# GpSimd lowers the tokens and the first key weights ahead of clearing the first query and key tiles

## The chip, the cores and the metric

The kernel runs on all eight NeuronCores of one Trainium2 chip, one program with the same instructions on each core and other tokens. The time is that of the slowest core, in microseconds of device time. A difference of about 1% (4.6 us) is what a measurement of this kernel can tell from no change.

## What is computed

A layer of latent attention and, behind it, two layers of windowed attention with a gated feed-forward part, on 2 sequences of 1024 tokens of 128 channels, in float32. Cut to what the change touches:

```
x  = x + latent_attention(layernorm(x))
x  = x + two_layers(layernorm(x))

latent_attention(y):
  nq  = rms(y @ w_cq);  ckv = rms(y @ w_ckv)
  q   = [nq @ w_dq_nope, rope(nq @ w_dq_rope)]          16 heads of 96
  k1  = [ckv @ w_dk_nope, rope(y @ w_krope) / 16]        branch 1: latent keys
  kw  = [y @ w_wink, rope]                               branch 3: keys of their own weights
  out = g0 * attn(q, k1, v1) + g1 * attn(q, 32 selected keys) + g2 * attn(q, kw, vw)
```

## The kernel before, in words

Each core owns up to 384 of the queries (three tiles of 128) and computes keys for all 1024 slots of its sequence. The first stage of the program, `latent_attention`, is driven by one table of steps, `ORDER` (line 88). Every engine walks the same list and issues only its part of each step, so the position of a step in the table sets its position in the queue of every engine that has a part in it. Between engines there are semaphores alone. A number behind a colon names one of three pairs of PSUM banks, which the steps use in turn.

The steps that matter here, in the order of the work:

- `st.u`: VectorE takes mean and variance of four token tiles (BN_STATS, BN_AGGR, L820 and L823), and adds epsilon (`var`, L825). `rv.u`: ScalarE makes the inverse root. `nm.u`: VectorE normalizes the four tiles (`y`, L829).
- `tx.u`: TensorE transposes the four tiles, ScalarE writes them to `yT` and, rounded to the matmul's format, to `yTh`. `yl.u`: GpSimd subtracts the two (`yTl`, L749). So a matmul of full precision becomes three of the rounded format; "lowers" in the title means this low part.
- `la.0`, `la.1`: the latent projections. `ss`, `kr`, `zq`, `zk`, `cn`, `dg` on VectorE: norms, rotation of the shared key, diagonal blocks. `mk.0` on VectorE: two casts, of the causal mask and of the identity, into the rounded format (L842 and L844).
- `wh.u`: ScalarE rounds a quarter of the key weights (`wkh`, L625). `wl.u`: GpSimd makes their low part (`wkl`, L744).
- `qA.0`, `qB.0`, `kA.0`, `kB.0`, `kC.0`: projections of the first four heads on TensorE, with VectorE multiplying by cosine and sine (L887 and L888 for `qA`, L911 and L912 for `kA`). `ab.0` (L398) is a small product of two weights. `ql.0` (L897) is VectorE's low part of the queries.
- `cq.u`: GpSimd clears rows 96 to 127 of the query tile `qp[u]` (L767) and sets two rows of it to one (L769). `cp.u`: it clears rows 96 to 127 of the key tile `kp[u]` (L757).
- `fl.u`: a matmul of no use to the result, which fills TensorE's time. `mx.*`: products whose row maxima VectorE reduces (L443, L938). `S.*`, `W.*`: scores, exponentials and weighted sums.

What waits for the clearing: SyncE's copies into `qp[0]` (step `qp.0`) wait for `qp_cleared`, its copy of two key rows (`rw.0`) waits for `kp_cleared`, and the first row of maxima (`mt.0`) waits for `rows_set`.

Of the kernel before, what the change touches and what calls it, by code (L numbers as in the profile page):

```python
# [85 lines left out]


ORDER = """
st.0 st.1 rv.0 rv.1 nm.0 cp.0 nm.1 cq.0 yl.0 yl.1 ss.0 kr.0 zq.0 kr.1 zk.0 wl.0 wl.1 dg.0 cn.0 dg.1 tx.0:2 tx.1:0 la.0:1 qp.0 mk.0 la.1:2 sq.0 wl.2
rr.0 wt.0 nq.0:0 qA.0:0 qt.0 wh.0 kp.0 wh.1 kA.0:1 kc.0:2 ab.0:2 st.2 ql.0 qh.0 kB.0:1 wh.2 wl.3 cp.1 qB.0:0 fl.0 fl.1 wh.3 qBl.0 kt.0 st.3 kh.0 kl.0  # L90
kC.0:2 kCl.0 fl.2 nm.2 nm.3 kp.1 rv.2 rv.3 rw.0 fl.3 fl.4 fl.5 v.0:0 v.1:1 rw.1 fl.6 fl.7 fl.8 fl.9 ynT.0:1 fl.10 kd.0 mx.0.0.0.0:2 cq.1 mx.0.1.0.0:1
mx.0.0.0.2:0 imp.0:2 ac.0 mx.0.1.0.1:0 mx.0.0.0.1:2 fl.11 mx.0.1.0.2:0 mx.0.0.1.1:1 mx.0.0.1.0:2 fl.12 mx.0.0.1.2:0 mx.0.1.1.0:2 mx.0.1.1.1:1
# [97 lines left out]
def latent_attention(nc, ins, K, E, late, ps, S, R, later):  # L190
    with ExitStack() as ctx:
        def sb(name, shape, dt=F32):
# [18 lines left out]
        kH1, kL1, kp, qp = K["kH1"], K["kL1"], K["kp"], K["qp"]  # L211
# [5 lines left out]
        gate, one1, top, hot, selT = (late[n] for n in ("gate", "one1", "top", "hot", "selT"))  # L217
        y, yT, wk, wwinv, wqn, wdk, wdv, wqnT, wdk_diag, cosn, causal, zqn, zk, sqk, sqq, ra, rb, kx1 = (E[n] for n in (
            "y", "yT", "wk", "wwinv", "wqn", "wdk", "wdv", "wqnT", "wdk_diag", "cosn", "causal", "zqn", "zk", "sqk", "sqq", "ra", "rb", "kx1"))
# [23 lines left out]
        def seen(i):  # L243

            return max(P * i - Q0, SKIP)

        def wait_filled(eng, *step):
            k, n = PLACE[step]
            eng.wait_ge(full[k], n + 1)
            return k  # L250

        def wait_read(eng, *step):
            k, n = PLACE[step]
            eng.wait_ge(free[k], n + 1)

        def nth(p, i, e):

            return 2 * (KT * p + i) + e
# [472 lines left out]
        @block.gpsimd  # L731
        def _(pool):

            for tile in (wdk_diag, late["diag"]):
                pool.memset(tile[:], 0.0).then_inc(R("diag_zero"), 1)
            pool.memset(late["one1"][:], 1.0).then_inc(R("one1"), 1)
            for step in STEPS:
                op, u = step[0], step[1]
                if op == "wl":
                    pool.wait_ge(S("rows_set"), 1)  # L740
                    pool.wait_ge(R("wkh"), u + 1)
                    src = wk[:, 4 * QK * u:4 * QK * (u + 1)].rearrange("c (r n m) -> c n r m", r=4, n=3)
                    hi, lo = (K[n][:, u].rearrange("c n (r m) -> c n r m", r=4) for n in ("wkh", "wkl"))
                    pool.tensor_tensor(lo, src, hi.bitcast(F32), ALU.subtract).then_inc(R("wkl"), 1)  # L744
                elif op == "yl":
                    pool.wait_ge(S("rows_set"), 1)
                    wait_read(pool, "tx", u)
                    keys = slice(BANK * u, BANK * (u + 1))
                    pool.tensor_tensor(K["yTl"][:, keys], yT[:, keys], K["yTh"][:, keys].bitcast(F32), ALU.subtract).then_inc(R("yTl"), 1)  # L749
                elif op == "cp":  # L750
                    if u == 1:
                        pool.wait_ge(R("wkl"), QUADS)
                        pool.wait_ge(R("kL1"), 2)
                        pool.wait_ge(R("masks"), 2)
                    else:
                        pool.wait_ge(R("one1"), 1)
                    pool.memset(kp[u][QK:].bitcast(F32), 0.0).then_inc(S("kp_cleared"), 1)  # L757
                elif op == "cq":
                    if u == 1:
                        pool.wait_ge(R("y_ready"), NT)  # L760
                        pool.wait_ge(R("weightsT"), 1)
                        pool.wait_ge(R("yTl"), 2)
                        wait_filled(pool, "la", 1)
                        for n in range(KT // 2):
                            wait_filled(pool, "v", n)
                    pool.wait_ge(S("kp_cleared"), u + 1)
                    pool.memset(qp[u][QK:].bitcast(F32), 0.0).then_inc(S("qp_cleared"), 1)  # L767
                    pool.wait_ge(S("qp_cleared"), u + 1)
                    pool.memset(qp[u][QK:QK + 2, :, :, HI, :].rearrange("r e a q -> r (e a) q").bitcast(F32), 1.0).then_inc(S("rows_set"), 1)  # L769
                elif op == "S":  # L770
                    i, e = step[2:]
                    b = u % 2
                    wait_read(pool, *step)
                    tile, lo = prs[:, nth(u, i, e) % NPR], seen(i)
                    if P * i >= Q0:

                        at = P * i - Q0
                        d = tile[:, :, lo:at + P]
                        n = 2 * (QT * u + i - Q0 // P) + e + 1
                        pool.affine_select(out=d, in_=d, pattern=[[0, 2], [1, at + P - lo]], compare_op=ALU.is_ge, fill=0.0, base=lo - at,  # L780
                                           channel_multiplier=-1).then_inc(S("masked"), 1)
                        pool.wait_ge(S("masked"), n)
                    if i == 1:
                        if u >= 2:
                            wait_filled(pool, "den", u - 2)
                        elif u == 1:
                            pool.wait_ge(S("k2_kept"), 1)
                        else:
                            wait_filled(pool, "imp", 0)
                            wait_filled(pool, "gate", 0)  # L790
                            for c in range(2):
                                wait_read(pool, "la", c)
                            pool.wait_ge(S("rows_set"), 2)
                        pool.tensor_tensor(psum[b][:, e, :, lo:], prs[:, nth(u, 0, e) % NPR, :, lo:], tile[:, :, lo:], ALU.add).then_inc(S(f"summed{e}"), 1)  # L794
                    elif i:
                        pool.wait_ge(S(f"summed{e}"), (KT - 1) * u + i - 1)
                        pool.tensor_tensor(psum[b][:, e, :, lo:], psum[b][:, e, :, lo:], tile[:, :, lo:], ALU.add).then_inc(S(f"summed{e}"), 1)  # L797
# [904 lines left out]
```

## Time and profile before

| | us |
|---|---|
| median of 3 runs | 456.5 |
| lowest and highest | 454.42, 457.09 |
| the profiled execution | 454.48 |
| its span, slowest core (core 3) | 452.8 |
| spans of the eight cores | 447.0 to 452.8 |
| busy: TensorE, VectorE, GpSimd, ScalarE | 88%, 69%, 55%, 48% |

The profiled execution is 2.0 us below the median, and 1.7 us of it lie outside the span of its slowest core. The profile shows one execution; its times count from the start of the span. A row gives start and duration of an instruction or of some equal ones in a row, and in brackets how long the engine was idle before it and who ended that.

### The profile page before, as it was taken

What the parts mean: (1) busy time and instruction counts of PE and PEld (TensorE: products, weight loads), DVE (VectorE), ACT (ScalarE), POOL (GpSimd) and SP (SyncE); (2) the same over time, 40 slices, a digit from 0 to 9 for tenths busy, and PEclk for the clock granted to TensorE, in tenths of its full rate; (3) what the DMA queues carried; (4) which work ended last, traced back from release to release, by engine and by line L of the source; (5) the groups of instructions that cost most, each with busy time, mean ns of one, the idle gap of its engine ahead of it and who ended that gap; (6) DMA issues with size and microseconds to landing.
All of it is one profiled execution on the core that took longest, in us unless ns stands there. A gap on an engine that the chain in (4) does not pass through costs nothing. (4 is left out here: it accounts for less than half of the span.)

```text
span 452.8 us, 7802 instructions; the slowest of 8 cores (447.0 to 452.8 us)
## 1 busy us (share of the span) xinstructions
PE 397.2 (88%) x2541; PEld 289.6 (64%) x2541; DVE 314.2 (69%) x785; ACT 218.0 (48%) x461; POOL 249.8 (55%) x228
## 2 busy tenths in 40 slices
PE   1689899899999999999899799999996777988696
PEld 1566567687676678686667577776864345864395
DVE  7589999967759777558678828166011598769884
ACT  2345043412653354553334452543642479868954
POOL 7220334971099198399177866788995773024010
PEclk9889999967999999999999999999999599999999
DMA  7956933000383700473700380470651020000200
GB/s 168 231 154 139 207 78 71 1 1 1 78 168 81 165 1 0 102 146 76 158 13 1 69 176 1 97 151 3 177 175 22 1 59 1 0 2 0 60 2 17
DMA packets 23319, 34.60 MB, mean 76 GB/s; under 512 B 9820, under 2 KB 16326, under 8 KB 21616
## 3 DMA queue, kind: packets, MB, share of 16 engines
q1 hardware_dynamic: 23136, 34.04, 33.9%
q8 instruction: 21, 0.34, 0.3%
q14 instruction: 18, 0.15, 0.1%
q10 hardware_dynamic: 144, 0.07, 0.1%
HBM read 10.44 MB, written 0.20 MB: 23 GB/s over the span
## 5 line engine op out<-in xcount | busy, mean ns | idle before, releaser
L797 POOL TENSOR_TENSOR psum<-psum,prs 128x712 f32<-128x712 f32 (+2 forms) x96 | 143.9, 1512 | 15.1 <-ACT prs L685 11.1
L685 ACT ACTIVATE prs<-ps 128x712 f32<-128x712 f32 (+2 forms) x128 | 89.1, 697 | 117.4 <-PE ps L466 103.3
L940 DVE TENSOR_REDUCE parts<-ps 128x1 f32<-128x640 f32 (+2 forms) x84 | 80.2, 955 | 35.8 <-PE ps L443 35.4
L794 POOL TENSOR_TENSOR psum<-prs 128x712 f32<-128x712 f32 x16 | 28.2, 1775 | 57.6 <-ACT prs L685 41.6
L464 PE MATMUL ps<-qp,kH 128*128 128x356 f32 (+1 forms) x128 | 46.5, 363 | 5.1 <-ACT prs L685 2.2
L488 PE MATMUL ps<-prs,cN 128*32 128x356 f32 (+2 forms) x256 | 44.2, 445 | 3.0 <-POOL prs L780 3.0
L488 PE MATMUL ps<-prs,V 128*32 128x356 f32 (+2 forms) x256 | 44.1, 446 | 0.0
L466 PE MATMUL ps<-qp,kH 128*128 128x356 f32 (+1 forms) x128 | 40.7, 318 | 0.0
L465 PE MATMUL ps<-qp,kL 128*128 128x356 f32 (+1 forms) x128 | 40.6, 318 | 0.0
L464 PE MATMUL ps<-qp,kp 128*128 128x356 f32 (+1 forms) x128 | 40.6, 317 | 0.0
L466 PE MATMUL ps<-qp,kp 128*128 128x356 f32 (+1 forms) x128 | 40.5, 316 | 0.0
L465 PE MATMUL ps<-qp,kp 128*128 128x356 f32 (+1 forms) x128 | 40.5, 316 | 0.0
L464 PEld LDWEIGHTS ps<-qp,kH 128*128 128x128 f32 x128 | 24.4, 190 | 22.9 <-ACT prs L685 9.8
L780 POOL TENSOR_SCALAR_AFFINE_SELECT prs<-prs 128x256 f32<-128x256 f32 (+1 forms) x48 | 23.7, 494 | 13.5 <-ACT prs L685 13.3
L954 DVE TENSOR_TENSOR tO<-ps,tO 128x356 f32<-128x356 f32 x8 | 4.2, 525 | 34.5 <-ACT tO L693 34.0
L488 PEld LDWEIGHTS ps<-prs,cN 128*32 128x32 f32 x256 | 12.1, 110 | 22.4 <-issue 19.1
L465 PEld LDWEIGHTS ps<-qp,kL 128*128 128x128 f32 x128 | 24.6, 192 | 0.9
L1391 POOL TENSOR_TENSOR f_turned<-f_turned,f_sines 128x512 f32<-128x512 f32 x12 | 16.0, 1339 | 16.4 <-DVE f_sines L1438 16.4
L466 PEld LDWEIGHTS ps<-qp,kH 128*128 128x128 f32 x128 | 24.5, 191 | 0.0
L942 DVE CUSTOM_DVE_ANT_0 ps<-ps,causalr 128x128 f32<-128x128 f32 x84 | 24.3, 290 | 0.1
L464 PEld LDWEIGHTS ps<-qp,kp 128*128 128x128 f32 x128 | 24.4, 190 | 0.0
L465 PEld LDWEIGHTS ps<-qp,kp 128*128 128x128 f32 x128 | 24.3, 190 | 0.0
(270 smaller groups left out, 931.0 us busy)
## 6 DMA issues: line engine op xcount, KB each, us to landing
kp<-ks SPq DMA_DIRECT2D x48, 256.0 KB, 4.8
qp<-qs SPq DMA_DIRECT2D x32, 192.0 KB, 3.1
qp<-qs SPq DMA_DIRECT2D x32, 96.0 KB, 3.0
wqkv<-in_w_qkv SPq DMA_DIRECT2D x1, 1536.0 KB
f_vO<-f_vN SPq DMA_DIRECT2D x10, 128.0 KB, 2.3
x<-in_x SPq DMA_DIRECT2D x4, 256.0 KB, 6.2
cs<-in_cos_slots SPq DMA_DIRECT2D x4, 256.0 KB, 8.3
wselk<-in_w_selk SPq DMA_DIRECT2D x1, 768.0 KB, 4.5
```

The costliest lines, as they stand in the source:

```text
L464: pe.matmul(o, kh, ql, start=True, stop=False)
L465: pe.matmul(o, kl, qh, start=False, stop=False)
L466: mm = pe.matmul(o, kh, qh, start=False, stop=True)
L488: mm = pe.matmul(ps[row:row + 32, OUT, lo:NQ], lhsT, prs[:, nth(u, i, e) % NPR, a, lo:], start=(i == 0), stop=(i == KT - 1))
L685: act.activation(prs[:, n % NPR, :, lo:], pair(k)[:, :, lo:NQ], ACT.Exp).then_inc(free[k], 1)
L780: pool.affine_select(out=d, in_=d, pattern=[[0, 2], [1, at + P - lo]], compare_op=ALU.is_ge, fill=0.0, base=lo - at, channel_multiplier=-1 ...
L794: pool.tensor_tensor(psum[b][:, e, :, lo:], prs[:, nth(u, 0, e) % NPR, :, lo:], tile[:, :, lo:], ALU.add).then_inc(S(f"summed{e}"), 1)
L797: pool.tensor_tensor(psum[b][:, e, :, lo:], psum[b][:, e, :, lo:], tile[:, :, lo:], ALU.add).then_inc(S(f"summed{e}"), 1)
L940: dve.tensor_reduce(parts[:, n, j, 0:1], scores[:, 0:2 * w - P], AX.X, ALU.max).then_inc(S("open_keys"), 1)
L942: dve.tensor_tensor_reduce(own, own, K["causalr"][:, P:].bitcast(F32), 1.0, -3.0e38, ALU.add, ALU.max, parts[:, n, j, 1:2]).then_inc(free[ ...
L954: dve.tensor_tensor(tO[u % 2][:, SKIP:], ps[:, OUT, SKIP:NQ], tO[u % 2][:, SKIP:], ALU.mult).then_inc(S("out_read"), 1)
L1391: pool.tensor_tensor(turned[i][t][:], turned[i][t][:], sines[i][t][:], ALU.add).then_inc(S(f"turned_{op[1]}"), 1)
```

## The change

GpSimd's part of the first 30 steps of the table is put in another order, and its waits are changed to fit. Before, it clears the key tile `kp[0]`, then the query tile `qp[0]`, then makes `yTl` and all quarters of `wkl`. Now it makes `yTl` and the first quarter of `wkl`, then clears `qp[0]`, then `kp[0]`, and then goes on with `wkl`. `yl` waits for no clearing any more, `cq.0` waits for the first quarter of `wkl`, `cp.0` for `cq.0`, and `wl.1` to `wl.3` for `cp.0`.

```diff
 ORDER = """
-st.0 st.1 rv.0 rv.1 nm.0 cp.0 nm.1 cq.0 yl.0 yl.1 ss.0 kr.0 zq.0 kr.1 zk.0 wl.0 wl.1 dg.0 cn.0 dg.1 tx.0:2 ...
+st.0 st.1 rv.0 rv.1 nm.0 yl.0 nm.1 yl.1 wl.0 cq.0 ss.0 kr.0 zq.0 kr.1 zk.0 cp.0 wl.1 dg.0 cn.0 dg.1 tx.0:2 ...
...
                 if op == "wl":
-                    pool.wait_ge(S("rows_set"), 1)
+                    if u:
+                        pool.wait_ge(S("kp_cleared"), 1)
                     pool.wait_ge(R("wkh"), u + 1)
...
                 elif op == "yl":
-                    pool.wait_ge(S("rows_set"), 1)
                     wait_read(pool, "tx", u)
...
                     else:
-                        pool.wait_ge(R("one1"), 1)
+                        pool.wait_ge(S("rows_set"), 1)
                     pool.memset(kp[u][QK:].bitcast(F32), 0.0).then_inc(S("kp_cleared"), 1)
...
-                    pool.wait_ge(S("kp_cleared"), u + 1)
+                        pool.wait_ge(S("kp_cleared"), 2)
+                    else:
+                        pool.wait_ge(R("wkl"), 1)
                     pool.memset(qp[u][QK:].bitcast(F32), 0.0).then_inc(S("qp_cleared"), 1)
```

GpSimd's queue at the start of the program, before. `one` is a column of ones, `kp` and `qp` are the key and query tiles, `wkl` the low part of the key weights.

```order
6 L735 MEMSET wdk_diag 128x512
7 L735 MEMSET diag 128x512
8 L736 MEMSET one 128x1
9 L757 MEMSET kp 32x4096
10 L767 MEMSET qp 32x3072
11 L769 MEMSET qp 2x4x384
12 L749 ISA
13 L749 TENSOR_TENSOR yTl<-yT,yTh 128x512 x2
14 L744 TENSOR_TENSOR wkl<-wk,wkh 128x384 x4
```

The same place after the change (lines behind L744 are one or two higher than before).

```order
8 L736 MEMSET one 128x1
9 L749 ISA
10 L749 TENSOR_TENSOR yTl<-yT,yTh 128x512 x2
11 L745 TENSOR_TENSOR wkl<-wk,wkh 128x384
12 L769 MEMSET qp 32x3072
13 L771 MEMSET qp 2x4x384
14 L757 MEMSET kp 32x4096
15 L745 TENSOR_TENSOR wkl<-wk,wkh 128x384 x3
```

The three memsets stand behind the first `wkl` and ahead of the other three, where they stood ahead of everything that reads data.

VectorE's queue is the same in both, down to the instruction. This is the part of it, from the changed program, beside which the memsets now stand: the diagonal blocks, the two casts of `mk.0`, `qA.0`, `qt.0` and `kA.0`.

```order
28 L841 COPY diag<-ps 32x4x32 x4
29 L844 CAST causalr<-causal 128x256
30 L846 CAST identr<-ident 128x128
31 L889 TENSOR_TENSOR qs<-ps,cs 128x2x384
32 L890 TENSOR_TENSOR ps<-ps,cs 128x2x384
33 L895 TENSOR_TENSOR qs<-ps,qs 128x384 x2
34 L913 TENSOR_TENSOR ks<-ps,cs 128x1024
35 L914 TENSOR_TENSOR ks<-ps,cs 128x1024
```

Nothing moved here, nor in the queues of TensorE, ScalarE and SyncE; only what GpSimd does at the same time is another.

## Rows read from the trace of the kernel before

**Rows 1.** Spans and mean granted TensorE clock of three cores.

```profile
core 3: 452.8 us, clock 0.962
...
core 5: 450.7 us, clock 0.970
core 6: 451.3 us, clock 0.973
```

**Rows 2.** Timeline of core 3, GpSimd: start, duration, operation, [idle before, releaser].

```profile
1.88 3.51 POOL L757 MEMSET kp<- 32x4096 f32 x1
5.44 2.65 POOL L767 MEMSET qp<- 32x3072 f32 x1
8.15 1.37 POOL L769 MEMSET qp<- 2x1536 f32 x1
...
21.89 0.99 POOL L744 TENSOR_TENSOR wkl<-wk,wkh 128x384 fp32r<-128x384 f32 x1 [7.24 <-ACT wkh L625]
...
32.07 1.30 POOL L744 TENSOR_TENSOR wkl<-wk,wkh 128x384 fp32r<-128x384 f32 x1 [5.97 <-ACT wkh L625]
```

**Rows 3.** Timeline of core 3, VectorE, first 12 us.

```profile
4.78 0.87 DVE L820 BATCH_NORM_STATS2 stats<-x 128x6 f32<-128x128 f32 x4 [1.50 <-DMA x<-in_x]
...
5.97 2.15 DVE L825 TENSOR_SCALAR var<-mv 128x4 f32<-128x4 f32 x1
...
8.60 0.96 DVE L825 TENSOR_SCALAR var<-mv 128x4 f32<-128x4 f32 x1
8.68 2.54 DVE L829 TENSOR_SCALAR y<-x,mv,rstd 128x128 f32<-128x128 f32 x8
```

**Rows 4.** Line 829 of core 3: ns min/median/max; then line 825 on core 7.

```profile
L829 DVE TENSOR_SCALAR y<-x,mv,rstd x8: 327/340/945, 8.7 to 10.9; 128x128 f32<-128x128 f32 x8
...
5.43 2.69 DVE L825 TENSOR_SCALAR var<-mv 128x4 f32<-128x4 f32 x1
```

**Rows 5.** Timeline of core 3, VectorE: the first cast and qA.

```profile
23.51 0.29 DVE L842 CAST causalr<-causal 128x256 fp32r<-128x256 f32 x1
...
24.41 0.96 DVE L887 TENSOR_TENSOR qs<-ps,cs 128x768 f32<-128x768 f32 x1 [0.47 <-PE ps L416]
```

**Rows 6.** Timeline of core 6, GpSimd and VectorE, the same place.

```profile
22.41 1.00 POOL L744 TENSOR_TENSOR wkl<-wk,wkh 128x384 fp32r<-128x384 f32 x1 [0.63 <-ACT wkh L625]
22.42 1.14 DVE L842 CAST causalr<-causal 128x256 fp32r<-128x256 f32 x1
```

**Rows 7.** Timeline of core 3 near 256 us, VectorE and GpSimd.

```profile
254.95 1.42 DVE L925 TENSOR_TENSOR ks<-ks 128x1024 fp32r<-128x1024 f32 x1
255.38 1.57 POOL L797 TENSOR_TENSOR psum<-psum,prs 128x256 f32<-128x256 f32 x1
256.29 1.74 DVE L925 TENSOR_TENSOR ks<-ks 128x1024 fp32r<-128x1024 f32 x1
```

**Rows 8.** Timeline of core 3, VectorE and TensorE, 28 to 32 us.

```profile
28.35 1.22 DVE L912 TENSOR_TENSOR ks<-ps,cs 128x1024 f32<-128x1024 f32 x1
...
29.04 1.11 PE L398 MATMUL ps<-wdk_diag,wqnT 128*96 128x128 f32 x8 [1.35 <-ACT kx L635]
29.91 0.47 PE L427 MATMUL ps<-yTl,wkh 128*128 128x512 f32 x1
...
31.55 0.96 DVE L897 TENSOR_TENSOR qs<-qs 128x768 fp32r<-128x768 f32 x1 [0.73 <-ACT qs L655]
```

**Rows 9.** Windows of core 3: length, busy PE, PEld, DVE, ACT, POOL, then clock.

```profile
20.00:22.00 2.00, 0.52 (x1) 0.50 (x2) 1.88 (x8) 0.99 (x2) 0.11 (x1) 0.50 0.92 305
...
26.00:28.00 2.00, 1.69 (x11) 1.19 (x9) 1.97 (x4) 0.27 (x1) 0.10 (x1) 0.86 0.33 51
...
36.00:46.00 10.00, 10.00 (x36) 5.73 (x34) 9.78 (x24) 6.53 (x12) 0.08 (x1) 1.00 0.80 170
```

**Rows 10.** Line 443 (first products for maxima) on core 5, then core 6.

```profile
L443 PE MATMUL ps<-kH,qp x48: 332/368/628, 44.2 to 304.1; 96*128 96x384 f32 x16, 96*128 96x512 f32 x16, 96*128 96x448 f32 x16
...
L443 PE MATMUL ps<-kH,qp x48: 334/366/628, 44.7 to 304.7; 96*128 96x384 f32 x16, 96*128 96x512 f32 x16, 96*128 96x448 f32 x16
```

More of the change, by code:

```diff
@@ L88 @@
 ORDER = """
-st.0 st.1 rv.0 rv.1 nm.0 cp.0 nm.1 cq.0 yl.0 yl.1 ss.0 kr.0 zq.0 kr.1 zk.0 wl.0 wl.1 dg.0 cn.0 dg.1 tx.0:2 tx.1:0 la.0:1 qp.0 mk.0 la.1:2 sq.0 wl.2
+st.0 st.1 rv.0 rv.1 nm.0 yl.0 nm.1 yl.1 wl.0 cq.0 ss.0 kr.0 zq.0 kr.1 zk.0 cp.0 wl.1 dg.0 cn.0 dg.1 tx.0:2 tx.1:0 la.0:1 qp.0 mk.0 la.1:2 sq.0 wl.2
 rr.0 wt.0 nq.0:0 qA.0:0 qt.0 wh.0 kp.0 wh.1 kA.0:1 kc.0:2 ab.0:2 st.2 ql.0 qh.0 kB.0:1 wh.2 wl.3 cp.1 qB.0:0 fl.0 fl.1 wh.3 qBl.0 kt.0 st.3 kh.0 kl.0
```

## The prediction

> **What bounds the kernel now.** First the spans of the cores [rows 1]: core 3 ends last at 452.8 us, and two others are within 2.1 us of it, so a shift of one core alone is worth little. Then the timelines of GpSimd and VectorE at the start, side by side, because the change touches nothing but GpSimd's order there. The reader is to see that the start is one chain: tokens land, VectorE takes statistics, ScalarE the root, VectorE normalizes, TensorE transposes, and so on, and that two of VectorE's short instructions in it are far too long [rows 3]. The first `var`, of four elements per partition, takes 2.15 us and ends at 5.97 + 2.15 = 8.12; GpSimd's memset of `qp` runs from 5.44 to 8.09 [rows 2]. The second `var` starts at 8.60 and ends at 9.56, and the first `y` needs 0.945 us instead of 0.33 [rows 4] and ends at 8.68 + 0.94 = 9.62; GpSimd's second memset ends at 8.15 + 1.37 = 9.52. On core 7, where the tokens came 0.54 us earlier, the first `var` starts at 5.43 and still ends at 8.12 [rows 4]. So VectorE waits for GpSimd's memset to end, and the start of the whole kernel hangs on it. BN_STATS does not: four of them take 0.87 us at 4.78, under the memset of `kp` [rows 2, 3].
>
> Behind that, from about 24.4 us on, VectorE has nearly no gaps (9.78 busy of 10 us) and TensorE has none (10.00 of 10) until the row maxima begin near 45 us [rows 9, 10]. What starts these two chains is what a microsecond at the start is worth.
>
> **What the change removes.** Without the memsets the second BN_STATS group starts at 6.05, `var` follows 5.97 - 4.78 = 1.19 us later as in the first group, and `y` 0.08 us behind that, at 7.32; unblocked it takes 0.33 and ends at 7.65, where it ended at 9.62. That is 1.97 us, and everything on the chain moves up by it: transposes, latents, norms. The later `wkh` of quarter 0 moves as well, so the first `wkl` of GpSimd runs from 21.89 - 1.97 = 19.92 to 20.91 [rows 2]. I assume that the loads of these steps have landed by then. Only one wait in this stretch is for a DMA, ScalarE's for quarter 1 of the key weights, and the step behind it in ScalarE's queue waits longer for TensorE than 1.97 us.
>
> **What it adds.** The same three memsets, at their own durations, behind that `wkl`: `qp` from 20.95 for 2.65 us to 23.60, its two rows for 1.37, `kp` for 3.51. In that time stand VectorE's two casts of `mk.0`, due at 23.51 - 1.97 = 21.54 [rows 5]. Do they wait as `var` did? Core 6 of this very execution shows the case: a `wkl` of GpSimd from 22.41 to 23.41, the cast starts 0.01 us later, takes 1.14 us and ends 0.15 behind GpSimd [rows 6]; alone it takes 0.29 [rows 5]. So yes: the first cast ends at 23.60 + 0.15 = 23.75.
>
> The Trainium skill says the same, in its page "SBUF — State Buffer", section "Who interferes with whom": casts, copies and tensor_scalar can take both of VectorE's port pairs, one of which belongs to GpSimd too, and the one that starts first keeps it for its whole instruction. By that rule the change trades one stall for another, and the rows agree (2.15, 1.14 us).
>
> What follows is the choice of this forecast: who goes next, GpSimd with the memset of the two rows, which it asks for 0.06 us after the first has ended (5.44 + 2.65 to 8.15 [rows 2]), or VectorE with its second cast.
>
> - If VectorE goes on, the second cast ends near 23.90 and `qA` starts at 23.93 instead of 24.41: 0.48 us earlier.
> - If GpSimd goes in between, behind the first cast, its 1.37 us end at 23.76 + 1.37 = 25.13, the second cast ends 0.10 later as the first `y` did (9.62 against 9.52), and `qA` starts at 25.25: 0.84 us later than before.
>
> The nearest rows are at 256 us, two VectorE instructions in a row with a waiting one of GpSimd [rows 7]: the first ends at 254.95 + 1.42 = 256.37, GpSimd's, waiting since 255.38, runs next to 256.95, and VectorE's second, issued at 256.29, takes 1.74 us where 1.22 is the rule of that size [rows 8]. GpSimd went in between. Both ends stay in the range; I take the second.
>
> **What a late qA costs.** `kA` ends 29.57 - 24.41 = 5.16 us behind the start of `qA` [rows 5, 8], at 30.41. TensorE's `kB.0` (L427) needs that pair of banks, and started at 29.91, right behind `ab.0`; it now starts at about 30.45, 0.54 us late, and TensorE has no gap from there to the maxima [rows 9]. VectorE's `ql.0` had 0.73 us of idle time before it [rows 8], so its 0.84 becomes 0.11. The end moves by 0.5 us on core 3. Cores 5 and 6 show that such a shift is not made good later: the cast of core 6 was blocked, its first maxima come at 44.7 against 44.2 [rows 10], and it ends at 451.3 against 450.7 [rows 1].
>
> **Edits at no cost, with their cover.** The clearing of `qp` ends at 25.1 and that of `kp` 3.5 us later, at 28.7; the second `wkl` comes behind that, at 29.7 at the latest, and the weights of quarter 1 are used only for the second four heads, behind the maxima. If that cover were gone, its delay would count in full. SyncE's copies into `qp` wait for `ql.0` (31.55 [rows 8]) and later work of VectorE, and its copies of key rows are later still, so no clearing is the last that they wait for. During the memset of `kp` VectorE runs only multiplications out of PSUM and BN_STATS, and the latter is shown to run freely. SyncE and ScalarE's queues are not touched.
>
> **The sum**, against the profiled execution: 454.48 + 0.5 = 455.0 us; the median stands 2.0 us above that execution, so 457.0.
>
> **Rivals.**
>
> *VectorE's second cast goes first.* Then `kA` ends at 29.09, `kB.0` starts up to 0.8 us earlier, and `ql.0` could start at 30.34. But the third `wkl` of GpSimd moves up to 32.07 - 1.97 = 30.10 and runs to 31.12, and `ql.0` may have to wait for it: before, it was GpSimd that waited for `ql.0` (1.30 us against 0.99 [rows 2]). So `ql.0` starts near 31.1, 0.45 us earlier than before, and the time is 456.5 - 0.5 = 456.0. For it: the cast is short and the second directly behind it. Against it: rows 7.
>
> The same section of the Trainium skill has a rule for this collision: a VectorE instruction with two SBUF inputs contends with a GpSimd instruction that reads SBUF, not with one that only writes it. By that rule `ql.0` waits for `wkl`, but would not wait for a memset. The 1.30 us of that `wkl` agree.
>
> *The casts don't collide*, because the first `wkl` or the memset behind it comes later than I think, or the casts earlier. Then `qA` starts at 22.44, `ab.0` ends at 28.2, `kB.0` starts 1.7 us earlier, and the time is 454.8. Against it: the first cast would have to be over before 20.95 and not start at 21.54, 0.9 us off, though cast and `wkl` hang on the same chain. From 456.5 that is 1.7 us less.
>
> *Slower: the clock falls a second time.* TensorE's clock was at its lower level, 1.2 GHz (0.50), in 20 to 22 us, after a stretch in which TensorE had little to do (0.52 busy of 2.0), and came back near 26.6 us (0.86 in 26 to 28) [rows 9], 5 us after dense work had begun at 21.5. In the forecast TensorE's work up to `kC` and `ab.0` is early and `kB.0` late: `ab.0` runs from 27.1 to 28.2, with 1.3 us of idle time before it as now [rows 8], and 2.2 behind it, where there was none. If the clock falls there and comes back after another 5 us of work, 2.4 of these are lost in a stretch without gaps [rows 9]: 457.0 + 2.4 = 459.4 us. It decides from `kB.0` being late, so only in the forecast's own case. Against it: the idle 1.35 us before `ab.0` left the clock alone.
>
> **Chances.** Forecast 0.45 (457.0), second cast first 0.25 (456.0), clock falls again 0.15 (459.4), no collision 0.10 (454.8), something else 0.05. The three cases next to each other and the clock's give the range; with the 1 us or so by which runs of one kernel differ (454.42 to 457.09) it is 454.2 to 459.8. A shift by over 1% would need 451.9 or 461.1, beyond every case: 0.04 and 0.05, the rest 0.91.
>
> **What would show it.** In the changed profile: `var` takes about 0.17 us and the first `y` ends near 7.7 (else the stall at the start was not the memset's). The first cast starts near 21.5 and ends 0.15 us behind the memset of `qp`. The second ends near 23.9 or near 25.2, which decides between the first two cases. `kB.0` starts near 30.4 with an idle gap before it, and the window 30 to 36 us shows the clock at 1.00, or not. The prediction is wrong if the gain at the start survives to the maxima (first product over 1 us earlier than before), or if a change of 1 us there is swamped by what the clock does after 90 us, which I can't foresee.

## The result and the profile after

| | before | after |
|---|---|---|
| median of 20 runs each, us | 455.50 | 457.68 |
| lowest run, us | 453.21 | 455.99 |
| profiled execution, slowest span, us | 452.8 | 456.3 |
| ratio after / before | | 1.0054, 95% interval 1.0038 to 1.0069 |

The changed kernel is slower by half a per cent, about 2.5 us (455.5 x 0.0054; 1.7 to 3.1 by the interval), which is within the 1% that was called no change. The time is 0.7 us above the predicted 457.0, but that is in part luck: the forecast added 0.5 us to a median of 456.5, and the kernel before came out at 455.5 in its 20 runs. The shift itself was five times the one forecast. In some executions the cores of one die run at a lower clock (0.92 where the others have 0.96) and end later; executions that are clearly longer by it are left out of the ratios, and two profiled ones of this kind have no entry under "end" in the table of the experiments. The start shows where the 2.5 us come from, in the order of the chain.

GpSimd on core 3, the answer to [rows 2]: start, duration, operation, [idle before, releaser].

```profile
9.93 2.52 POOL L749 TENSOR_TENSOR yTl<-yT,yTh 128x512 fp32r<-128x512 f32 x2 [8.10 <-ACT yTh L611]
19.70 0.99 POOL L745 TENSOR_TENSOR wkl<-wk,wkh 128x384 fp32r<-128x384 f32 x1 [7.25 <-ACT wkh L625]
20.75 2.65 POOL L769 MEMSET qp<- 32x3072 f32 x1
23.46 1.41 POOL L771 MEMSET qp<- 2x1536 f32 x1
24.92 3.51 POOL L757 MEMSET kp<- 32x4096 f32 x1
28.51 1.01 POOL L745 TENSOR_TENSOR wkl<-wk,wkh 128x384 fp32r<-128x384 f32 x1
```

VectorE on core 3, the answer to [rows 3], [rows 5] and the VectorE rows of [rows 8].

```profile
5.75 0.17 DVE L827 TENSOR_SCALAR var<-mv 128x4 f32<-128x4 f32 x1
...
7.00 0.17 DVE L827 TENSOR_SCALAR var<-mv 128x4 f32<-128x4 f32 x1
7.08 2.14 DVE L831 TENSOR_SCALAR y<-x,mv,rstd 128x128 f32<-128x128 f32 x8
...
21.39 2.16 DVE L844 CAST causalr<-causal 128x256 fp32r<-128x256 f32 x1
23.47 1.48 DVE L846 CAST identr<-ident 128x128 fp32r<-128x128 f32 x1
24.98 0.96 DVE L889 TENSOR_TENSOR qs<-ps,cs 128x768 f32<-128x768 f32 x1
...
28.91 1.22 DVE L914 TENSOR_TENSOR ks<-ps,cs 128x1024 f32<-128x1024 f32 x1
...
31.30 0.95 DVE L899 TENSOR_TENSOR qs<-qs 128x768 fp32r<-128x768 f32 x1
```

The stall at the start is gone (`var` 0.17 for 2.15 us), and two casts are long instead. The first ends at 21.39 + 2.16 = 23.55, 0.15 behind the end of GpSimd's big memset (20.75 + 2.65 = 23.40). The second ends at 24.95, 0.08 behind the memset of the two rows (24.87): GpSimd went in between.

TensorE on core 3, the answer to the TensorE rows of [rows 8].

```profile
26.86 1.11 PE L398 MATMUL ps<-wdk_diag,wqnT 128*96 128x128 f32 x8 [1.35 <-ACT kx L635]
30.18 0.50 PE L427 MATMUL ps<-yTl,wkh 128*128 128x512 f32 x1 [2.21 <-DVE ks L914]
30.52 0.39 PE L428 MATMUL ps<-yTh,wkl 128*128 128x512 f32 x1
...
31.26 0.63 PE L428 MATMUL ps<-yTh,wkl 128*128 128x512 f32 x1
31.68 0.63 PE L429 MATMUL ps<-yTh,wkh 128*128 128x512 f32 x1
```

Windows of core 3, the answer to [rows 9]; columns: length, busy TensorE, granted clock, DMA share, GB/s.

```profile
26.00:28.00 2.00, 1.11 (x8) 1.00 0.99 243
28.00:30.00 2.00, 0.00 (x0) 1.00 0.76 282
30.00:32.00 2.00, 1.82 (x6) 0.79 0.00 0
32.00:34.00 2.00, 2.00 (x4) 0.50 0.00 0
34.00:36.00 2.00, 2.00 (x7) 0.86 0.00 0
```

The same windows of the kernel before, core 3: the clock was at 1.00 from 28 us on.

```profile
28.00:30.00 2.00, 0.96 (x9) 1.00 1.03 213
30.00:32.00 2.00, 2.00 (x10) 1.00 0.85 308
32.00:34.00 2.00, 2.00 (x8) 1.00 0.49 190
```

In the changed kernel `ab.0` (L398) runs early, then TensorE is idle for 2.21 us until `kA` is read out, and about 1 us after `kB.0` has begun the clock falls: the same product of 512 columns takes 0.63 us instead of 0.39. The time lost to the clock is (0.21 + 0.50 + 0.14) x 2 = 1.7 us. The same happens on all eight cores, somewhere between 28 and 36 us: 1.7 us on seven of them and 3.4 on core 7. On core 7 the clock fell at 28.7 us (0.67 on the mean of 28 to 30 us), 0.8 us ahead of `kB.0` (29.49), so 0.4 of its 3.4 us lie in time in which TensorE was idle anyway.

The first products for the maxima, on core 5 and then core 6, the answer to [rows 10].

```profile
L443 PE MATMUL ps<-kH,qp x48: 336/367/628, 47.0 to 309.0; 96*128 96x384 f32 x16, 96*128 96x512 f32 x16, 96*128 96x448 f32 x16
...
L443 PE MATMUL ps<-kH,qp x48: 332/366/632, 47.9 to 308.4; 96*128 96x384 f32 x16, 96*128 96x512 f32 x16, 96*128 96x448 f32 x16
```

They come at 47.0 and 47.9 for 44.2 and 44.7, far more than the 0.5 us of the forecast.

### The profile page after: what moved, and what is told of

The parts are those of the page before. It is cut to its first block and busy times, and to the rows that moved or that the text cites. A ratio compares the mean times of both kernels' runs of the same rounds, so it can differ in the third digit from the quotient of the medians.

```text
span 456.3 us, 7799 instructions; the slowest of 8 cores (452.0 to 456.3 us)
## 1 busy us (share of the span) xinstructions
PE 397.9 (87%) x2541; PEld 289.4 (63%) x2541; DVE 315.7 (69%) x785; ACT 218.1 (48%) x461; POOL 249.6 (55%) x228
## 5 line engine op out<-in xcount | busy, mean ns | idle before, releaser
L464 PEld LDWEIGHTS ps<-qp,kp 128*128 128x128 f32 x128 | 24.5, 191 | 0.0
L466 PEld LDWEIGHTS ps<-qp,kp 128*128 128x128 f32 x128 | 24.5, 191 | 0.0
L465 PEld LDWEIGHTS ps<-qp,kp 128*128 128x128 f32 x128 | 24.5, 191 | 0.0
```

The lines of the kernel that those rows point to most:

```text
L464: pe.matmul(o, kh, ql, start=True, stop=False)
L465: pe.matmul(o, kl, qh, start=False, stop=False)
L466: mm = pe.matmul(o, kh, qh, start=False, stop=True)
```

## The experiments

Fourteen rows in one table, so that each experiment below can refer to it. The ratio is against runs of the kernel before on the same chip at the same time. Each other number is a mean over the eight cores of the one profiled execution: when `kB.0` (its first product on TensorE) starts and how long TensorE was idle just before; the time lost to the clock between 27 and 38 us (the sum over windows of 1 us of 1 minus the granted clock); when the first products for the maxima start (the first of them is on L442, 0.5 us ahead of the L443 that the rows above show); and the end of the core's last instruction.

| kernel | ratio to before, 95% | kB.0 | idle | clock | maxima | end |
|---|---|---|---|---|---|---|
| before | 1 | 29.1 | 0.1 | 0.0 | 44.4 | 450.2 |
| after | 1.0054 [1.0038, 1.0069] | 30.0 | 2.4 | 1.9 | 47.0 | 453.7 |
| after, again | 1.0038 [1.0012, 1.0063] | 29.6 | 2.3 | 2.1 | 46.7 | 453.2 |
| casts first | 1.0037 [1.0003, 1.0071] | 30.6 | 0.0 | 1.1 | 46.1 | 454.0 |
| clearing behind casts | 0.9930 [0.9887, 0.9974] | 27.6 | 0.0 | 0.0 | 42.9 | 449.7 |
| the same, again | 0.9965 [0.9934, 0.9996] | 27.7 | 0.0 | 0.0 | 42.9 | 448.4 |
| fillers in the gap | 1.0022 [0.9981, 1.0064] | 29.9 | 0.4 | 0.0 | 45.3 | 451.6 |
| fillers, again | 1.0037 [1.0002, 1.0073] | 30.1 | 0.5 | 0.0 | 45.4 | |
| keys early, queries late | 0.9930 [0.9897, 0.9963] | 27.2 | 0.0 | 0.0 | 42.5 | 449.3 |
| the same, again | 0.9968 [0.9941, 0.9995] | 27.5 | 0.0 | 0.0 | 42.8 | 448.3 |
| only queries moved | 1.0061 [1.0025, 1.0097] | 29.9 | 2.3 | 1.7 | 46.8 | 453.6 |
| late kB alone | 1.0115 [1.0054, 1.0176] | 30.0 | 2.5 | 2.1 | 47.1 | |
| the same, again | 1.0060 [1.0030, 1.0090] | 30.0 | 2.5 | 2.1 | 47.0 | 454.5 |
| late kB with fillers | 1.0032 [1.0000, 1.0063] | 30.1 | 0.5 | 0.0 | 45.4 | 452.3 |

**Casts first.** In the changed kernel `mk.0` goes ahead of `cn.0` and `tx.0`, out of the memset's way. Two short pieces of one line of the table of steps:

```diff
-... cp.0 wl.1 dg.0 cn.0 dg.1 tx.0:2 tx.1:0 la.0:1 qp.0 mk.0 la.1:2 sq.0 wl.2
+... cp.0 wl.1 dg.0 mk.0 cn.0 dg.1 tx.0:2 tx.1:0 la.0:1 qp.0 la.1:2 sq.0 wl.2
```

> The changed kernel with VectorE's two casts (mk.0) moved ahead of the latents' product and the second diagonal blocks, so that they stand before GpSimd's memset of the query tile begins. Theory 1 (the memset blocks the casts, the late kA leaves TensorE idle, and its clock falls for some 4 us): casts take 0.3 and 0.2 us, qA starts near 22.5 us, no idle gap of 2 us ahead of kB, clock 1.00 from 28 to 36 us, first maxima 1.5 to 2 us earlier than in the kernel before, time 453.8 us where the kernel before takes 455.5 (ratio 0.996). Theory 2 (the casts cost only their own delay of under 1 us, and the other 1.5 to 2 us that the change lost come from the clearing itself or from what the shift does after 90 us): the maxima come earlier too, but the time stays at 456 or above (ratio 1.001 or more).

It missed: the new place is no better. Core 0, GpSimd and then VectorE:

```profile
19.29 1.00 POOL L745 TENSOR_TENSOR wkl<-wk,wkh 128x384 fp32r<-128x384 f32 x1 [6.29 <-ACT wkh L625]
20.35 2.69 POOL L769 MEMSET qp<- 32x3072 f32 x1
23.09 1.37 POOL L771 MEMSET qp<- 2x1536 f32 x1
24.52 3.51 POOL L757 MEMSET kp<- 32x4096 f32 x1
```

```profile
19.31 1.13 DVE L844 CAST causalr<-causal 128x256 fp32r<-128x256 f32 x1
20.36 2.76 DVE L846 CAST identr<-ident 128x128 fp32r<-128x128 f32 x1
23.15 0.49 DVE L876 TENSOR_TENSOR cN<-ps,rrms 128x128 f32<-128x128 f32 x2
23.56 1.23 DVE L841 COPY diag<-ps 32x128 f32<-32x128 f32 x4
```

The first cast starts 0.02 us behind a `wkl` and waits for it; the second starts 0.01 behind the big memset, which had slipped in between, and waits for that. `cN` and the diagonal blocks, which read PSUM, run beside the next two memsets and are not held up (0.49 and 1.23 us). Since the casts now stand ahead of `cn.0`, the stall delays TensorE's products as well: on cores 0, 1 and 7 the low clock lasts until 32 to 33 us without a break, on the others until 26 to 28. There `kB.0` starts late (30.6) with no idle time before it, and on the five cores whose clock is back by then the maxima follow 15.3 us later. Both theories had expected early maxima, so the kernel doesn't decide between them; it shows once more, on eight cores, who goes in between.

**Clearing behind the casts.** One more wait of GpSimd in the changed kernel:

```diff
                     else:
                         pool.wait_ge(R("wkl"), 1)
+                        pool.wait_ge(R("masks"), 2)
                     pool.memset(qp[u][QK:].bitcast(F32), 0.0).then_inc(S("qp_cleared"), 1)
```

> The changed kernel with one more wait: GpSimd clears the query tile only when VectorE's two casts are done. Order on every engine as in the changed kernel. Theory 1: as with the casts moved, qA near 22.5 us, no second low clock, maxima 1.5 to 2 us earlier than before the change, ratio 0.996. GpSimd then ends its clearing of the key tile near 29.5 us and the later quarters of wkl come after 30.5 us, which may hold up the low part of the queries on VectorE for up to 0.5 us. Theory 2: ratio 1.001 or more.

VectorE on core 3:

```profile
21.38 0.29 DVE L845 CAST causalr<-causal 128x256 fp32r<-128x256 f32 x1
21.59 0.22 DVE L847 CAST identr<-ident 128x128 fp32r<-128x128 f32 x1
22.28 0.96 DVE L890 TENSOR_TENSOR qs<-ps,cs 128x768 f32<-128x768 f32 x1 [0.47 <-PE ps L416]
...
28.52 1.09 DVE L828 TENSOR_SCALAR var<-mv 128x4 f32<-128x4 f32 x1
```

GpSimd on core 3:

```profile
21.93 2.65 POOL L770 MEMSET qp<- 32x3072 f32 x1 [1.25 <-DVE identr L847]
24.65 1.38 POOL L772 MEMSET qp<- 2x1536 f32 x1
26.08 3.51 POOL L757 MEMSET kp<- 32x4096 f32 x1
```

The casts take 0.29 and 0.22 us, `qA` comes at 22.28, `kB.0` directly behind `ab.0`, and no clock falls. The whole loss of the change hung on this meeting of two casts and two memsets; without it the freed start is a gain of 1.5 us at the maxima. A smaller meeting is left: `var` at 28.52 waits for the memset of `kp` (29.59), 1.09 us for 0.17.

The same kernel was timed once more, again in twelve runs.

> The changed kernel with the one wait (the query tiles' clearing behind both casts) once more, with more rounds. If the gain of its first run (0.993) is real and comes from the changed start with the two collisions gone, the ratio is 0.993 to 0.998, the first maxima are near 42.9 us on the mean of the cores and no second stretch of half clock shows. If the first run was a lucky one, the ratio is within 0.002 of 1.000.

0.9965, with maxima at 42.9: the gain is there again, and at 0.35% it is half of what the first runs gave.

**Fillers in the gap.** The changed kernel, with three filler products more than it had (384 columns each, about 0.7 us each, nothing reads them), put between `ab.0` and `kB.0`; `qA`, the casts and `kA` are as late as before. It tells a cost of the clock from a cost of the delay.

```diff
-... ab.0:2 st.2 ql.0 qh.0 kB.0:1 wh.2 wl.3 cp.1 qB.0:0 fl.0 fl.1 ...
+... ab.0:2 st.2 ql.0 qh.0 fl.0 fl.14 fl.15 kB.0:1 wh.2 wl.3 cp.1 qB.0:0 fl.16 fl.1 ...
```

> The changed kernel with three more filler products (384 columns each, about 0.72 us each, of no use to the result) on TensorE between ab.0 and kB.0, where it was idle for 2.2 us. The casts stay blocked. Theory 1: the clock stays at 1.00 from 28 to 36 us, kB.0 still starts near 30.3, and of the changed kernel's 2.5 us over the kernel before 2.0 go: ratio 1.001 (456.0 us). Theory 2: the blocked casts are as before, TensorE's clock is no cause, so the time stays at that of the changed kernel, ratio 1.005 (457.7 us).

Windows of core 5, with the same columns as above:

```profile
28.00:30.00 2.00, 1.25 (x5) 1.00 0.76 87
30.00:32.00 2.00, 2.00 (x9) 1.00 0.70 187
32.00:34.00 2.00, 2.00 (x8) 1.00 0.73 288
```

The clock stays at 1.00 on every core. `kB.0` is as late as in the changed kernel (29.9 against 30.0) and the maxima come 1.7 us earlier. At the end the cores are 2.1 us earlier on their mean (451.6 against 453.7), but the interval of the ratio, [0.9981, 1.0064], includes the changed kernel's 1.0054. So both were run again, together:

> The changed kernel itself, on the same chip as the next runs. Both theories: ratio near 1.005, first maxima at 46.9 to 48.1 us on the cores, clock at 0.50 in 30 to 32 us or in 32 to 34 us.

> The changed kernel with the three fillers between ab.0 and kB.0 once more, now with the changed kernel beside it. The first look had the clock at 1.00 throughout and the maxima at 45.6 to 46.0 us, but its time was too scattered to tell. Theory 1: 1.5 us or more below the changed kernel (ratio 1.001 to 1.002). Theory 2: equal to the changed kernel within 0.5 us.

1.0038 [1.0012, 1.0063] for the change and 1.0037 [1.0002, 1.0073] for the fillers. The maxima of the fillers' run are early again (45.4 against 46.7), yet in its time nothing of that is to be seen: the expectation of 1.001 to 1.002 missed.

**Keys early, queries late.** Which of the memsets has to move? Here `kp` is cleared first, as before the change, and `qp` behind both casts (the waits of `cp.0`, `yl` and `wl.1` are changed to fit the order):

```diff
-st.0 st.1 rv.0 rv.1 nm.0 yl.0 nm.1 yl.1 wl.0 cq.0 ss.0 kr.0 zq.0 kr.1 zk.0 cp.0 wl.1 ...
+st.0 st.1 rv.0 rv.1 nm.0 cp.0 nm.1 yl.0 yl.1 wl.0 cq.0 ss.0 kr.0 zq.0 kr.1 zk.0 wl.1 ...
...
                         pool.wait_ge(R("wkl"), 1)
+                        pool.wait_ge(R("masks"), 2)
```

> The key tile is cleared first as in the kernel before (1.9 to 5.4 us, ahead of the first var), the query tile behind the first wkl and behind the two casts. Theory 1: the gain at the start is kept whole and nothing collides, ratio 0.996, and no worse than clearing both tiles behind the casts, since the third wkl isn't held up. Theory 2: ratio 1.001 or more.

The second kernel is this one without the wait for `masks`:

> Half of the change: the key tile is cleared first, as before, and only the query tile behind the first wkl, where it meets the casts. Theory 1: all of the loss comes from the query tile's two memsets, so as the changed kernel: casts 2.2 and 1.5 us, clock low at 30 to 33 us, maxima near 47.5 us, ratio 1.005. Theory 2 (the 3.5 us of clearing the key tile beside qA, qt and kA slows these too): better than the changed kernel by 1 us or more.

With the wait the ratio is 0.993, without it 1.0061, the casts take 2.16 and 1.48 us again, and the clock falls on all eight cores. So the place of the `kp` memset makes no difference that these runs can show, and both the gain and the loss of the change lie with `qp`. In the first of the two kernels the `var` of the later tokens is free as well, 0.17 us for the 1.09 above. VectorE on core 3:

```profile
27.80 0.17 DVE L829 TENSOR_SCALAR var<-mv 128x4 f32<-128x4 f32 x1
```

**Late kB alone.** The last question is whether the idle time suffices, without any long cast. The kernel with the keys early and the queries late, which has none, gets one wait on TensorE:

```diff
                 elif op in ("kA", "kB", "kC"):
                     wh, wl = (K[n][:, u, "ABC".index(op[1]), :] for n in ("wkh", "wkl"))
+                    if op == "kB" and u == 0:
+                        pe.wait_ge(S("q_lo"), 1)
```

> From the kernel with nothing in the casts' way (keys cleared early, queries behind the casts; its maxima came at 42.4 to 44.0 us). Here kB.0 waits in addition for the low part of the queries (ql.0), so that it starts some 1.5 to 2 us later behind an idle gap, without any blocked cast. Theory 1: the clock falls behind the gap and is back some 4 us after kB.0 has begun, so the maxima come later by the delay of kB.0 and by 2 us more, near 47 us. Theory 2: the clock stays up or doesn't matter, maxima later by the delay alone, near 45 us.

Only four runs of it were timed, between 456.6 and 462.9 us, so the 1.0115 has a wide interval; it was run again beside its base and beside a kernel that has the same wait and the three fillers ahead of `kB.0`.

> The version with the late key-tile gate (keys' spare rows cleared first, query tiles cleared behind both casts) once more, as the base for the next two kernels. If its gain is real, the ratio to the kernel before is again about 0.993; first maxima near 42.5 us on the mean of the cores.

> That version with one more wait, TensorE's first key product behind the low half of the first query. Theory 1 (TensorE's idle time ahead of kB, 2.45 us in the first run of it, drops the clock and that is the cost): kB starts about 29.7 us, the clock stands at 0.50 for some 4 us behind it, first maxima near 47 us, ratio 1.005 to 1.012. Theory 2 (the loss of the changed kernel came from the ports and the casts, not from the clock): the casts are as short as in the version without the wait, so the maxima move only by the delay of kB itself, under 1.5 us, and the ratio stays below 0.999.

> The same late key product, with three filler products that TensorE does while it waits ahead of it. Theory 1 (the clock is what costs): the granted clock stays near 1.00 through kB and qB, first maxima 44 to 45 us, about 2.5 us earlier than with the wait alone, and the ratio falls by 0.004 to 0.006, to about 1.000. Theory 2 (the delay itself is what costs): the clock stays up but the maxima are still near 47 us and the ratio is the one without fillers.

The base came out at 0.9968, less of a gain than the 0.993 of its first runs, with maxima at 42.8 (42.5 the first time). Late `kB` without fillers (the second time), core 5, TensorE and its windows:

```profile
26.48 1.11 PE L398 MATMUL ps<-wdk_diag,wqnT 128*96 128x128 f32 x8 [1.35 <-ACT kx L637]
30.05 0.47 PE L429 MATMUL ps<-yTl,wkh 128*128 128x512 f32 x1 [2.45 <-issue]
...
31.09 0.63 PE L429 MATMUL ps<-yTl,wkh 128*128 128x512 f32 x1
```

```profile
28.00:30.00 2.00, 0.00 (x0) 1.00 0.92 206
30.00:32.00 2.00, 1.95 (x6) 0.62 0.97 349
32.00:34.00 2.00, 2.00 (x5) 0.53 0.28 108
```

With fillers, core 5, the same two views:

```profile
27.02 2.10 PE L404 MATMUL ps<-cs,ident 128*128 128x384 f32 x6
29.63 0.47 PE L429 MATMUL ps<-yTl,wkh 128*128 128x512 f32 x1 [0.52 <-issue]
...
30.40 0.39 PE L429 MATMUL ps<-yTl,wkh 128*128 128x512 f32 x1
```

```profile
28.00:30.00 2.00, 1.49 (x6) 1.00 0.77 163
30.00:32.00 2.00, 2.00 (x9) 1.00 0.78 224
32.00:34.00 2.00, 2.00 (x8) 1.00 0.70 258
```

The wait alone makes the changed kernel's picture out of the best one: idle 2.45 us, the clock falls on eight of eight cores, maxima 47.0, ratio 1.006. With the gap filled and `kB.0` as late (30.1), the clock stays, the maxima come 1.6 us earlier (2.5 had been expected), and the cores end 2.2 us earlier on the mean. The ratio is 1.0032; about 1.000 had been expected. Both sides of the cost stand apart here: the delay of `kB.0` moves the maxima by its own size (27.5 to 30.1 and 42.8 to 45.4, both 2.6 us), the clock adds 1.6. The times of these three kernels, run together, follow the maxima: against the base the late `kB` costs 0.0092 of 455 us, 4.2 us, where the maxima moved by 4.2 (42.8 to 47.0), and with the fillers 0.0064, 2.9 us, where they moved by 2.6.

**One rule for all of them.** From the start of `kB.0` to the maxima every kernel with a steady clock takes 15.3 or 15.4 us on the mean of the cores (44.4 - 29.1, 42.9 - 27.6, 45.3 - 29.9, 42.5 - 27.2, 45.4 - 30.1), whatever GpSimd does; with the second fall of the clock, with the casts short or long, it is 16.9 to 17.1. Single cores stray by up to 0.5 us (15.8 on cores 6 and 7 of the late `kB` with fillers); beyond that, nothing else of the start reaches the maxima in these runs.

## Why the prediction was right and where it was wrong

**The stall at the start.** Right in mechanism and size. `var` takes 0.17 us. The first `y` ends at 7.08 + 0.34 = 7.42, where 7.65 was said; the tokens had landed 0.2 us earlier in this execution.

**The casts.** Right: the first ends 0.15 us behind the memset, as said (23.55 for 23.75, the same 0.2 earlier).

**Who goes next.** Right: GpSimd, on all eight cores (the second cast takes 1.48 us on each). The row on which the choice rested, [rows 7], was of other operations and far away in time, but of the same situation. In all of these kernels the start of GpSimd's memset stands 0.01 to 0.02 us ahead of that of the second cast (23.46 and 23.47 on core 3), so the runs don't tell whether the engines take turns or whether the one that asks first goes first. `qA` starts at 24.98 (25.25 said).

**The delay of kB.0.** Right in kind, on the small side. On core 3 it starts at 30.18, 0.27 later than in [rows 8] (0.54 said). But core 3 had been the latest of the eight, since its `ab.0` ended late; on their mean `kB.0` moved from 29.1 to 30.0, by 0.9 us. The new wait sets its start on every core (29.5 to 30.5), so the delay should have been measured against the mean.

**The step that failed: that TensorE has only the delay of `kB.0` to pay.** The end was put at +0.5 us, with the clock left alone "because the idle 1.35 us before `ab.0` left the clock alone", and the fall of the clock was a rival with a chance of 0.15. The fall happened, on every core, in both executions of the changed kernel. The maxima moved by 2.6 us, of which 0.9 are the delay and, by the two pairs with and without fillers, 1.6 to 1.7 the clock. The rival had the mechanism. Its total, 459.4 from a base of 456.5, is a shift of 2.9 us where 2.5 were measured, but it is put together from other sizes: 0.5 for the delay, which measured 0.9, and 2.4 for the clock, which took half of 5 us of work where the windows show 1.7 us on most cores. The argument against it compared the wrong things. Before the change TensorE had 1.35 us of idle time and then steady work from `ab.0` on; after it, 1.35, then 1.1 us of work, then 2.2 more, which no row of the profile before showed it to survive. The rival stood worked out, and the same gap of 2.2 us was in it; what was missing was to price the likeliest case with the gap that it itself made.

The Trainium skill, in "TensorE: Matmul & The Clock Gate", section "Terms", puts the penalty at the time spent at the reduced clock times the share of pulses left out. By that rule the changed kernel would lose the 1.9 us of the table; the traces give 1.6 to 1.7 at the maxima, a little less. Part of the difference is low clock in idle time, which costs nothing: on core 7 the 3.4 us moved the maxima by 2.85 (18.14 us behind `kB.0`, where 15.29 is the rule).

**No collision (454.8).** The two versions that take it away show that this case was worked out well: `kB.0` is 1.4 to 1.9 us earlier than before (1.7 said), and the ratios, 0.993 to 0.997, give 452.3 to 454.1 us against the median of 455.5.

**Kp, wkl and SyncE at no cost.** Right for `kp`: the kernel in which only the queries' memsets are moved loses as much as the changed one. `ql.0` started at 31.30, 0.25 us earlier than before and not 0.11 later; `qA` had been 0.27 us less late than said (0.57 for 0.84), and no idle time is left ahead of `ql.0`.

**From the maxima to the end.** Right that nothing is made good: +2.6 us at the maxima became +3.5 on the mean of the cores and 2.5 by the ratio. But the evidence for it was thin, one pair of cores: over the eight cores of that same execution the time from the maxima to the end runs from 402.0 us (core 2) to 408.0 (core 1), far more than the 0.5 at stake. As a mean of the cores it is 405.5 to 407.9 us over the rows that have an end (448.3 - 42.8 is 405.5, 454.0 - 46.1 is 407.9), in no order that the edits explain, and this scatter is why differences under 2 us at the maxima are hard to see in the ratios.

**What stays open.** That the clock costs 1.6 us at the maxima is shown twice. That it costs as much in the time is not: of three pairs with and without fillers, two differ in the expected direction (1.0054 to 1.0022, which were not run together, and 1.0060 to 1.0032, which were), with intervals that overlap, and one not at all (1.0038 and 1.0037, run together). The whole loss, against the version without the collision, is shown: 1.0054 [1.0038, 1.0069] against 0.9965 [0.9934, 0.9996].

**A better version.** Both kernels that clear the query tile behind the casts beat both the kernel before and the changed one; between them (0.9930 and 0.9965, 0.9930 and 0.9968) nothing can be told.

## What to carry to other kernels

A memset of GpSimd can be free in its own queue and still cost VectorE up to its whole length: before moving it, list what VectorE does at its new place, and let it wait for the last cast or tensor_scalar between SBUF tiles there (the two kinds that were held up here). When a change moves one TensorE step early and leaves the next late, the hole between them has a second price in the clock; write that price into the likeliest case, or fill the hole. Price a delay set by a wait against the mean of the cores, not against the core that happens to be last.

## What the runs showed of the hardware

- With two casts of VectorE in a row and a memset of GpSimd due between them, GpSimd went in between every time: eight of eight cores in the changed kernel (second cast 1.48 us), and eight of eight with the casts first (second cast 2.76 us, alone 0.22). The memset's start was 0.01 to 0.02 us the earlier one each time.
- A short instruction waits like a long one: a `var` of four elements per partition waited 0.92 us more than its 0.17 for the memset of `kp`.
- Idle 1.35 us before `ab.0` alone left TensorE's clock at 1.00; with 1.1 us of work and 2.45 us of idle time behind it (1.3 to 2.9 in the changed kernel) the clock fell to 0.50 (1.2 GHz) on eight of eight cores, between 1.9 us ahead of the start of `kB.0` and 1.0 us behind it. Three products of 384 columns in that hole kept it at 1.00 (2.4 GHz) on eight of eight.
